# Cross-attention and FP4 FFN on eight cores: loads in one queue, projections and side work at other places

**Trace summary.** The page is one execution under the profiler, slowest core; times in us unless marked ns, Lnnn a source line. Parts: engine busy times, 40 slices in busy tenths (PEclk is TensorE's granted clock), DMA queues, the critical chain, the costliest instruction groups (busy, mean ns, idle before and its releaser), DMA issues.

```text
span 158.9 us, 2770 instructions; the slowest of 8 cores (152.8 to 158.9 us)
## 1 busy us (share of the span) xinstructions
PE 142.4 (90%) x1068; PEld 74.5 (47%) x1068; DVE 107.7 (68%) x237; ACT 92.9 (58%) x120; POOL 27.0 (17%) x45
## 2 busy tenths in 40 slices
PE   6649559699999899999999999999999989998981
PEld 2238346354433344433444334553555666675650
DVE  1020643879639999898659998999634896998800
ACT  0320212286578987989999999578692644253210
POOL 4000020000000970008003000450110210407300
PEclk9999977999999999999999999999999999999999
DMA  4899999300000000000000000000000001000001
GB/s 61 186 223 208 326 378 294 138 6 2 0 4 0 0 4 2 0 0 4 0 0 4 0 0 0 4 2 4 0 0 0 0 0 39 0 0 0 34 34 41
DMA packets 3040, 7.94 MB, mean 50 GB/s; under 512 B 336, under 2 KB 1360, under 8 KB 2768
## 3 DMA queue, kind: packets, MB, share of 16 engines
q1 hardware_dynamic: 2304, 6.69, 14.4%
q10 hardware_dynamic: 720, 1.05, 3.0%
HBM read 7.21 MB, written 0.52 MB: 49 GB/s over the span
## 4 chain that ended last, share of the span: by engine, by line
PE 71%; DVE 12%; DMA 9%; ACT 2%; issue 2%; SPq 1%; POOL 1%; DVEq 0%; POOLq 0%
PE score L909 37%; PE o_ps L909 20%; PE bankM L909 11%; DMA bv<-b_v 9%; DVE xn L537 2%; DVE wgu_raw L476 1%; DVE stat L527 1%; ACT hqT L391 1%; SPq L225 1%; DVE wsc L470 1%; ACT xn L379 1%; PE bankM L920 1%; DVE hid L729 1%; PE bankM L1030 1%; DVE qz L556 0%
## 5 line engine op out<-in xcount | busy, mean ns | idle before, releaser
L428 ACT ACTIVATE prob<-score,bsh 128x1024 f32<-128x1024 f32 x64 | 67.4, 1111 | 13.4 <-PE score L909 10.7
L909 PE MATMUL score<-qz,kT 32*128 32x512 f32 x256 | 39.7, 639 | 0.1
L909 PE MATMUL o_ps<-prob,v_aug 128*17 128x256 f32 x512 | 34.0, 382 | 0.0
L909 PEld LDWEIGHTS o_ps<-prob,v_aug 128*17 128x17 f32 x512 | 12.1, 96 | 26.9 <-ACT prob L428 9.9
L909 PEld LDWEIGHTS score<-qz,kT 32*128 32x128 f32 x256 | 13.3, 183 | 10.9 <-issue 8.9
L909 PE MATMUL score<-wguT,xqT 128*128 128x352 f32 x40 | 12.5, 463 | 0.0
L280 POOL TENSOR_SCALAR rstd<-mv 128x2 f32<-128x2 f32 x4 | 1.0, 258 | 64.7 <-DVE mv L530 48.1
L316 POOL TENSOR_TENSOR hid<-hid,qsc 128x352 f32<-128x352 f32 (+2 forms) x8 | 6.0, 763 | 21.7 <-DVE hid L729 11.1
L909 PE MATMUL score<-wdT,hqT 128*128 128x256 f32 x36 | 8.7, 387 | 1.0 <-ACT hqT L391 1.0
L542 DVE TENSOR_SCALAR kT<-score,wk_in 128x256 f32<-128x256 f32 x4 | 1.9, 481 | 11.2 <-PE score L909 9.6
L909 PEld LDWEIGHTS score<-wguT,xqT 128*128 128x128 f32 x40 | 7.4, 190 | 4.3 <-issue 0.4
(11 more groups left out here) (176 smaller groups left out, 205.9 us busy)
## 6 DMA issues: line engine op xcount, KB each, us to landing
mask_in<-mask SPq DMA_DIRECT2D x2, 1024.0 KB, 21.8
wgu_raw<-w_gate_up SPq DMA_DIRECT2D x2, 704.0 KB, 17.6
wd_raw<-w_down SPq DMA_DIRECT2D x1, 768.0 KB, 21.0
cT<-ctx SPq DMA_DIRECT2D x2, 256.0 KB, 7.8
cT<-ctx SPq DMA_DIRECT2D x1, 512.0 KB, 10.3
out<-xn SPq DMA_DIRECT2D x4, 128.0 KB, 1.9
wk_in<-w_k ACTq DMA_DIRECT2D x2, 128.5 KB, 8.0
wq_in<-w_q ACTq DMA_DIRECT2D x1, 257.0 KB, 17.1
```

What stands on the lines that cost most here:

```text
L428: nc.scalar.activation(prob[:, t % NPROB, 2 * p:2 * p + 2, :], score[:, u:u + 2, :], ACT.Exp, scale=SCALE, bias=bsh[:, hf, m, p:p + 1]).th ...
L909: return nc.tensor.matmul(out, lhsT, rhs, start=start, stop=stop)
```

**Old kernel.**

- time, median of 3: 159.34 us (158.66 to 160.04)
- the profiled execution: 160.73 us, span 158.9 us (slowest core; the cores 152.8 to 158.9)
- busy, share of span: TensorE 142.4 us (90%), VectorE 107.7 (68%), ScalarE 92.9 (58%), GpSimd 27.0 (17%)
- chain that ended last: TensorE 71%, VectorE 12%, DMA 9%, ScalarE 2%, issue 2%
- loads: 7.21 MB read; w_down, the last, is issued at 11.45 us and lands 21.0 us later

**Reference program.**

```python
# _L0_xattn_ref and _L0_ffn_ref, x: (8, 512, 256), ctx: (8, 1024, 256), 16 heads of 16
q = proj(layernorm(x), w_q, b_q); k = proj(ctx, w_k, b_k); v = proj(ctx, w_v, b_v)
scores = einsum('bhqd,bhkd->bhqk', q, k) / sqrt(16)
scores = where(mask == 0, -1e9, scores)
a = einsum('bhqk,bhkd->bhqd', softmax(scores), v)
x = x + a.transpose(0, 2, 1, 3).reshape(B, S, 256) @ w_o.T + b_o
def fp4_linear(x, w):                       # w_gate, w_up: (704, 256), w_down: (256, 704)
    return einsum('bsk,nk->bsn', fp4_quant_dequant(x), fp4_quant_dequant(w))   # blocks of 16
n = layernorm(x)
h = silu(fp4_linear(n, w_gate)) * fp4_linear(n, w_up)
x = x + fp4_linear(h, w_down)
```

**Modification.** All loads go out on SyncE's queue in another order: first quarter of ctx, w_k, second quarter of ctx, x of the first half, the other half of ctx, w_q, w_v, b_v, half of the gate and up weights, mask, x of the second half, the rest. w_k is stored with the biases of K and Q in rows of 576 elements (two rows of 257 per partition before), and b_v and b_o come from the host as 128 equal rows. Warm-up matmuls are 10 instead of 16. Ahead of set 0 there are now all eight K projections and no V; V tiles 0 and 1 are projected in set 1, tiles 2 to 7 in sets 2 to 7, all in `bankM`. The bias of K's second block is added by ScalarE instead of VectorE, its squares are made in sets 1 and 2 by ScalarE (half of them by VectorE before), and the norms of it are taken in sets 3 and 4. The looks at the mask move from sets 8, 10, 17 and 18 to sets 3 to 6. The `EARLY` steps run in slot 0 instead of slot 1.

```diff
     WPIECE = 704
...
     DPIECE = IK * D // 2
-    WARM = 16
+    WARM = 10
     BANKM = 7
...
     FLAG_AT = 24
-    LOOKS = {8: 0, 10: 1, 17: 2, 18: 3}
+    LOOKS = {3: 0, 4: 1, 5: 2, 6: 3}
+    SQUARES = {1: 0, 2: 1}
     AHEAD = {2: 2, 3: 3}
...
         primed = sb("primed", [P, 1])
...
         bv, bo = sb("bv", [P, D]), sb("bo", [P, D])
-        wk_in, wq_in = sb("wk_in", [P, MT, DC * P + 1]), sb("wq_in", [P, MT, DC * P + 1])
-        bk, bq = wk_in[:, :, DC * P], wq_in[:, :, DC * P]
+        wkb, wq_in = sb("wkb", [P, io["w_k"].shape[1]]), sb("wq_in", [P, MT, DC * P])
+        wk_in = wkb[:, 0:MT * DC * P].rearrange("p (m k) -> p m k", m=MT)
+        bk, bq = (wkb[:, MT * DC * P + MT * n:MT * DC * P + MT * (n + 1)] for n in range(2))
         wvT, woT = sb("wvT", [P, DC, D]), sb("woT", [P, DC, D])
...
             return ap.unsqueeze(2).to_broadcast([P, ap.shape[1], BLK])
...
         def v_bank(kt):
-            whole = o_ps[:] if kt < 2 else score[:, 5, :] if kt < 4 else bankM[:]
-            return whole[:, D * (kt % 2):D * (kt % 2 + 1)]
+            return bankM[:, D * (kt % 2):D * (kt % 2 + 1)]
...
             def load(dst, src, s):
...
-            for u, (lo, hi) in enumerate(((0, 1), (1, 2), (2, QUARTERS))):
-                load(cT[:, lo:hi], io["ctx"][:, lo:hi], ctx_loaded[u])
-            load(bv[:], io["b_v"].partition_broadcast(P), bv_loaded)
-            for u in range(2):
+            load(cT[:, 0:1], io["ctx"][:, 0:1], ctx_loaded[0])
+            load(wkb[:], io["w_k"], wk_loaded)
+            load(cT[:, 1:2], io["ctx"][:, 1:2], ctx_loaded[1])
+            load(xres[:, 0:2, :], io["x"][:, 0:2, :], x_loaded[0])
+            load(cT[:, 2:4], io["ctx"][:, 2:4], ctx_loaded[2])
+            load(wq_in[:].rearrange("p m k -> p (m k)"), io["w_q"], wq_loaded)
+            load(wvT[:], io["w_v"], wv_loaded)
+            load(bv[:], io["b_v"], bv_loaded)
+
+            def load_gate_up(u):
                 cols = slice(DC * I * u, DC * I * (u + 1))
                 load(wgu_raw[:, cols], io["w_gate_up"][:, cols], wgu_loaded[u])
-            load(xres[:, 2:4, :], io["x"][:, 2:4, :], x_loaded[1])
+
+            load_gate_up(0)
             for u in range(2):
                 load(mask_in[:, 2 * u:2 * u + 2, :], io["mask"][:, 2 * u:2 * u + 2, :], mask_loaded[u])
+            load(xres[:, 2:4, :], io["x"][:, 2:4, :], x_loaded[1])
+            load_gate_up(1)
             load(woT[:], io["w_o"], wo_loaded)
-            load(bo[:], io["b_o"].partition_broadcast(P), bo_loaded)
+            load(bo[:], io["b_o"], bo_loaded)
             load(wd_raw[:], io["w_down"], wd_loaded)
...
         def _(act):
-            def load(dst, src, s):
-                act.dma_start(dst, src).then_inc(s, 16)
-
-            for m in range(MT):
-                load(wk_in[:, m], io["w_k"][:, m], wk_loaded[m])
-            load(wvT[:], io["w_v"], wv_loaded)
-            load(xres[:, 0:2, :], io["x"][:, 0:2, :], x_loaded[0])
-            load(wq_in[:], io["w_q"], wq_loaded)
             act.wait_ge(ones_ready, 1)
             nc.scalar.activation(primed[:], ones[:], ACT.Exp)
+
+            def keep_k1(n, lo, src):
+                act.wait_ge(k1_filled, n)
+                nc.scalar.activation(kT[:, 1, lo:lo + 256], src, ACT.Identity, bias=bk[:, 1:2]).then_inc(k1_kept, 1)
...
                 act.wait_ge(x_scaled, t - TH + 1)
...
-            for u in range(2):
-                act.wait_ge(k_kept, u + 1)
-                square_k(0, 256 * u, 256, k_squared)
-                act.wait_ge(k1_kept, u + 1)
-                square_k(1, 256 * u, 256, k1_squared)
+            act.wait_ge(k_kept, 1)
+            square_k(0, 0, 256, k_squared)
+            keep_k1(1, 0, score[:, 1, 0:256])
+            act.wait_ge(k_kept, 2)
+            square_k(0, 256, 256, k_squared)
+            keep_k1(2, 256, score[:, 3, 0:256])
+            act.wait_ge(k_kept, 3)
+            square_k(0, 512, 256, k_squared)
+            act.wait_ge(k_kept, 4)
+            square_k(0, 768, 256, k_squared)
             act.wait_ge(xt_filled, 1)
             nc.scalar.copy(xT[:, 0].rearrange("p c s -> p (c s)"), bankM[:]).then_inc(xt_kept, 1)
-            act.wait_ge(k_filled, 4)
-            nc.scalar.activation(ksq[:, 0, 768:S2], score[:, 2, 0:256], ACT.Square, bias=bk[:, 0:1]).then_inc(k_squared, 1)
-            act.wait_ge(k_kept, 3)
-            square_k(0, 512, 256, k_squared)
+            keep_k1(3, 512, score[:, 1, 0:256])
             act.wait_ge(q_filled, 1)
-            nc.scalar.activation(qsq[:, 0, 1, :], score[:, 1, 0:SH], ACT.Square, bias=bq[:, 1:2]).then_inc(q_squared, 1)
+            nc.scalar.activation(qsq[:, 0, 1, :], score[:, 4, 0:SH], ACT.Square, bias=bq[:, 1:2]).then_inc(q_squared, 1)
             act.wait_ge(qz_ready, 1)
-            nc.scalar.activation(qsq[:, 0, 0, :], score[:, 4, 0:SH], ACT.Square, bias=bq[:, 0:1]).then_inc(q_squared, 1)
+            nc.scalar.activation(qsq[:, 0, 0, :], score[:, 0, 0:SH], ACT.Square, bias=bq[:, 0:1]).then_inc(q_squared, 1)
+            keep_k1(4, 768, score[:, 3, 0:256])
...
                             evac((0,) + st)
...
                         look(LOOKS[t])
+                    if t in SQUARES:
+                        act.wait_ge(k1_kept, 4)
+                        square_k(1, 512 * SQUARES[t], 512, k1_squared)
             for st in BY_ACT:
...
                 dve.wait_ge(k_filled, n)
...
-            def keep_k1(n, lo, src):
-                dve.wait_ge(k1_filled, n)
-                nc.vector.tensor_scalar(kT[:, 1, lo:lo + src.shape[1]], src, bk[:, 1:2], None, ALU.add).then_inc(k1_kept, 1)
-
-            def square_k1():
-                dve.wait_ge(k1_kept, 3)
-                src = kT[:, 1, 512:S2]
-                nc.vector.tensor_tensor(ksq[:, 1, 512:S2], src, src, ALU.mult).then_inc(k1_squared, 1)
-
             def masked(hf, m, bank):
...
                 if kt == 0:
...
                     dve.wait_ge(vones_ready, 1)
-                dve.wait_ge(v_filled, (2, 2, 4, 4)[kt] if kt < 4 else kt + 1)
+                dve.wait_ge(v_filled, max(kt + 1, 2))
                 bank = v_bank(kt)
...
             dve.wait_ge(head_ready, 1)
...
             keep_k(1, 0, score[:, 0, 0:256])
-            keep_k1(1, 0, score[:, 1, 0:256])
-            keep_v(0)
-            keep_v(1)
             keep_k(2, 256, score[:, 2, 0:256])
-            keep_k1(2, 256, score[:, 3, 0:256])
             moments(0)
-            keep_v(2)
-            keep_v(3)
             scaled(0)
-            peak_k(1, 0, 0, score[:, 4, :])
-            keep_k(3, 512, score[:, 0, 0:256])
-            dve.wait_ge(k_squared, 3)
-            keep_k(4, 768, score[:, 2, 0:256])
-            masked(0, 0, score[:, 4, 0:SH])
+            keep_k(3, 512, score[:, 4, 0:256])
+            keep_k(4, 768, score[:, 5, 0:256])
+            peak_k(1, 0, 0, o_ps)
+            peak_k(2, 0, 1, score[:, 2, :])
+            masked(0, 0, score[:, 0, 0:SH])
             dve.wait_ge(q_squared, 1)
-            masked(0, 1, score[:, 1, 0:SH])
-            peak_k(2, 0, 1, score[:, 5, :])
+            masked(0, 1, score[:, 4, 0:SH])
             peak_q(3, 0, o_ps)
...
             shifts(1, 0, (0,), o_ps)
+            keep_v(0)
+            keep_v(1)
             weight((0,), 0, 1)
-            keep_k1(3, 512, bankM[:])
-            square_k1()
             weight((1,), 0, 1)
+            keep_v(2)
             weight((0, 1), 1, 3)
+            weight((0,), 3, 4)
+            keep_v(3)
+            peak_k(4, 1, 0, bankM)
+            weight((1,), 3, 4)
+            weight((0,), 4, 5)
             keep_v(4)
-            weight((0, 1), 3, 4)
+            peak_k(5, 1, 1, bankM)
+            spread(0, (1,), 5)
+            weight((1,), 4, 5)
             keep_v(5)
-            weight((0, 1), 4, 6)
+            shifts(2, 0, (1,), bankM)
+            weight((0, 1), 5, 6)
             keep_v(6)
...
             keep_v(7)
-            peak_k(4, 1, 0, bankM)
-            weight((0,), 7, 8)
-            peak_k(5, 1, 1, bankM)
-            spread(0, (1,), 5)
-            weight((1,), 7, 8)
-            shifts(2, 0, (1,), bankM)
+            weight((0, 1), 7, 8)
             moments(1)
...
                 g, kt = divmod(t, KT)
...
                 if t == 0:
+                    pe.wait_ge(q_squared, MT)
+                    pe.wait_ge(n_taken, 2)
+                    pe.wait_ge(k1_kept, 4)
+                elif t == 1:
+                    pe.wait_ge(qz_ready, 2)
                     pe.wait_ge(k_kept, 4)
-                    pe.wait_ge(k_squared, 3)
-                    pe.wait_ge(k1_kept, 2)
-                    pe.wait_ge(qz_ready, 2)
-                    pe.wait_ge(q_squared, 1)
-                elif t > 1:
+                else:
                     pe.wait_ge(exp_done, 2 * t - 2)
-                if t == 1:
-                    pe.wait_ge(q_squared, 2)
-                    pe.wait_ge(n_taken, 2)
                 if kt == 0:
                     pe.wait_ge(qz_ready, g + 1)
```

(85 more changed lines are left out.)

**Effect.** Change in run time: +3.0%.

The changed kernel is slower: ratio 1.0298 to the kernel before, 95% interval 1.017 to 1.0425 (163.18 and 165.09 us against 158.66 to 160.04). Those are two of its four executions; in the other two (182.73 and 183.66 us) four and two cores of one die had a mean granted clock of 0.81 to 0.87, which no core had in the 27 executions of the kernel before that later stood beside the experiments, so that its plain median is 173.91 us, and what follows compares executions and cores without that unless it says otherwise. The profiled execution took 163.18 us, its span 160.6 us; the eight cores lie between 158.0 and 160.6 us (152.8 to 158.9 before).

The account below looks back on a forecast made before the run. It took the start to be bound by VectorE's in-order wait for b_v, and TensorE to have hardly a gap from set 0 on. Sum: 159.3 - 9.8 + 3 - 1 = 151.5 us, range 148 to 155.5.

Parts of the forecast that it names:

- Set 0 at 19.5 instead of 29.3 us: Start of the kernel: with V and b_v off the path, the first scores come near 19.5 us, 9.8 us earlier.
- a forecast of 6 to 7: Loads ahead of set 0: ctx's first quarter and w_k, 0.55 MB, land at about 6 to 7 us.
- 3 us given back in the sets: Sets: four more V tiles add 4.2 us, K's two projections leave (2.0 less, partly hidden before); counted as 3 us lost.
- 1 us gained by slot 0 and the looks: Sets: looks move under TensorE-bound sets, slot 0 fills waits, less one early out-projection step; about 1 us net gain.
- the first out-projection step would wait about 1 us: First out-projection step, now in slot 0: it comes about 1 us before its input is ready.
- the 0.3 us in five other steps: Steps in slot 0: each fills TensorE's wait for the exponentials, an estimated 0.3 us gained in each of five steps.
- The forecast's way to 161 us: Slower side: fuller ScalarE and VectorE make weight rounding late, gate steps wait, one queue loads slowly; slower given 0.03.

**Why the prediction was wrong.**

**The main cause.** The change makes the first scores start 6.3 us earlier (mean of the cores, 8.0 on the slowest), and the kernel loses that and 4.1 us more, in three places: in the sets 0 to 7 up to the turned x of the second half, the transposes in set 8 from which its Q is projected (7.0 us); right behind it, partly under a lower clock (1.5); and at two steps that now stand in slot 0, between the scores and the PV (the matmuls with V) of a set, ahead of their input (1.9). The largest single piece was an order in VectorE's queue. The moments and the scaling of x's second half stood behind the bias add of V tile 7, which came to stand in set 7 instead of set 4. Moving those two alone to an earlier place in VectorE's queue gave back 4.3 us of mean span (160.1 to 155.7), putting the FFN and out-projection steps of sets 17 to 29 back behind PV 2.3 (to 157.8), both together 6.0 (to 154.1, the kernel before has 155.2). With both the kernel took 0.9981 of the time before (0.9922 to 1.004), and with V tiles 0 and 1 moved from set 1 to set 0 besides, 0.9788 (0.9726 to 0.985).

In the forecast's own terms: it added up 9.8 us gained ahead of set 0, 3 given back in the sets and 1 gained by the looks and slot 0, which is 7.8 us faster. Measured on the mean of the cores it was 6.3 gained, 8.5 given back and 1.9 lost, which is 4.1 us slower.

**Set 0 at 19.5 instead of 29.3 us: the start was right, the gain too large.** The first scores came at 18.1 to 21.3 us by core. The loads behind it were sized nearly right too: w_k landed at 7.5 us against a forecast of 6 to 7. But 29.3 was the slowest core of that execution; the mean was 25.6, so the gain that a typical execution could pass on was nearer 6 than 10.

**3 us given back in the sets, for TensorE's added V tiles less K's two projections: this step failed, it was 8.5.** On most cores the stretch from the first scores to the turned x grew from 25.3 to 32.2 us, and that from there to the second Q from 6.1 to 7.5. The term counted TensorE's added work and nothing else. That work was right in size (2.2 us by its own sum, counted as 3): with all waits removed (V tiles 0 and 1 in set 0, x's second half normalized early) the stretch is 27.2 us, 1.8 above before. What the term left out, each taken from the edit that removed it:
- 2.7 us of wait for the turned x. VectorE was not fuller (19.0 us busy in the stretch, 19.3 before); it stood 10.1 us (2.3 before) at bias adds of V that TensorE delivered late and then one in a set, with the moments of x queued behind the last: they began 28.5 us after the first scores instead of 21.3. Taking moments and scaling out of that place gave 29.4 instead of 32.2. Part of this can be the scaling itself, two of which took 2.5 us in the old place, as in the kernel before, and 0.4 us each in the new one.
- 2.3 us in sets 0 and 1. TensorE waited for the first exponential with nothing to do, made V tiles 0 and 1 only behind the scores of set 1, and then waited 0.9 for their bias add. With the two tiles in set 0 the stretch fell from 29.4 to 27.2 us.
- The clock. After the wait for the turned x the granted clock was 0.50 to 0.82 on the cores from 54 to 58 us, so partly at the lower of TensorE's two levels (1.2 GHz), and eight score matmuls took 2.02 instead of 1.07 us. Without the wait the clock was 1.00 there and the way to the second Q 6.8 us instead of 7.5. So the dip and a last 1.0 us of wait for the scaled x cost 0.6 together on most cores, since without them TensorE waits 1.4 us for VectorE to empty the o_ps bank and 0.6 for the copy of the turned x instead. On 5 of the 16 cores in two profiled executions of the changed kernel the dip was longer and the way took 8.5 to 8.9 us. The 0.7 that 6.8 has over the 6.1 of before was not taken apart by a run.

The Trainium skill, "PSUM — Partial Sum Buffer", section "Engine vs sequencer instructions", says of ScalarE, VectorE and GpSimd that their queues are "strict FIFO". The trace agrees: x's second half needed nothing but its load, all loads had landed by 28 us, and yet its moments ran at 49.7 us on the slowest core, behind bias adds at which VectorE stood idle; GpSimd, which takes the moments next, stood idle 36.08 us for them, to 50.8 us (29.0 in the kernel before).

**1 us gained by slot 0 and the looks: this step failed, they cost 1.9.** The forecast saw that the first out-projection step would wait about 1 us (0.98 in the trace). It missed the same at the first gate step in set 25, which needs a flag that VectorE writes behind the transposes of set 23's output: 1.23 us, of which 1.0 is lost, since behind PV it waits 0.2. And the 0.3 us in five other steps were not there: in the kernel with the steps put back, the stretch from the second Q to the gate step is 38.1 us as before, and with them in slot 0 it is 39.0, longer by the first of the two losses alone. The looks gave nothing either: that stretch held three of them before and none after, and it is 38.1 us in both when the steps stand behind PV. Those sets were not held by ScalarE by enough to show.

**The forecast's way to 161 us** named late weights, ScalarE and VectorE too full, and a slow single queue. The time went that way, but by a queue of VectorE's that stood still, not a full one; at the gate step what was late was the flag; and the single queue moved 354 GB/s from 8 to 12 us on the mean of the cores (227 before).

**Does the loads' part pass on?** With the loads alone changed in the kernel before and 10 warm-up matmuls, cores at full clock took 153.0 us, 2.2 less; with 4 the kernel took 1.0024 of the time before (0.9927 to 1.0122). So the early sets of the kernel before do not eat a gain made ahead of them (25.33 us in both), and the losses in the sets belong to the new places of V and the steps. What does eat into it is the end: with 4 warm-up matmuls set 0 came 1.3 us earlier, and 0.9 of that was lost between the issue of the last store and the end of the span, for a reason that stays open. The looks in sets 3 to 6 cost nothing that shows: with V tiles 0 and 1 in set 0 TensorE was busy 27.13 of the 27.16 us of that stretch.

**To carry to other kernels.**

Work that moves into a later stage takes with it everything that stands behind its consumers in an in-order queue: when a producer is spread over sets, list what its consumer's engine does next and who needs that, since a wait shows there and not at the moved work. A filler step belongs into a wait only if its own input is surely ready; at the end of a group of sets, where the input comes from the group's last result, one place later left 0 and 0.2 us of wait here, and one place earlier 1.0 and 1.2. And take the gain of an earlier start from the mean of the cores, not from the slowest one.

**What the runs showed of the hardware.**

The granted clock has a level between the two that a wait brings: 0.81, in the traces kept reached between 11 and 13 us and held to the end. With the loads alone changed and 16 warm-up matmuls TensorE had worked 5.75 us of 1 to 7 and 3.70 of 7 to 11 on core 0, the DMA engines had a share of 0.75 and 0.92, and all eight cores fell in every execution (ratio 1.0998). With 4 warm-up matmuls in the same kernel TensorE worked 2.52 us of 1 to 7 and 4.00 of 7 to 11, on core 1, and none of 32 cores fell; with 10, 28 of 48 did. In the changed kernel cores fell in 5 of 8 executions, in the kernel before in none of 27. Cores fell in pairs, 0 with 1, 2 with 3, and so on. Four of the cores in the profiled execution with the loads alone changed and 10 warm-up matmuls:

```profile
core 0: 152.1 us, clock 0.998
core 1: 155.7 us, clock 0.977
core 2: 171.4 us, clock 0.822
core 3: 172.2 us, clock 0.816
```

The Trainium skill, "TensorE: Matmul & The Clock Gate", section "Seeing it yourself", states a third state at 13/16 of the clock (0.812), set by a peak-current limiter. The level agrees with the 0.81 of these windows. The page has it take a whole die at once; here cores 2 and 3 were at it while 0 and 1 of the same die were not, so the measurement decides: it took pairs. That the warm-up has a part in it is shown by the three runs that differ in the number of warm-up matmuls alone (32 of 32, 28 of 48 and 0 of 32 cores with 16, 10 and 4); what exactly sets it off stays open, since the changed kernel with 4 warm-up matmuls still had cores that fell, in 3 of 5 executions.

VectorE's scaling of a 128x256 tile took 0.40 us in one place and up to 1.47 us in another of the same program, where GpSimd multiplied a weight meanwhile. That the two go together is seen in the traces; no run changed GpSimd's work alone.
